# Row sums one image earlier, whole-image loads and a joined store in a gated grid convolution

### Which function is being tuned?

```python
def gate(v):                       # v: group norm of x, 32 groups of 4 channels
    y = v.mean(axis=(2, 3))
    return sigmoid(relu(y @ w_fc1.T) @ w_fc2.T)

def layer(x):
    xg = gn(x) * gate(gn(x))[:, :, None, None]
    xw = xg.reshape(b, c, n).transpose(0, 2, 1) @ gcn_w
    # every pixel: itself, the pixel above and the one to the left,
    # each weighted by rsqrt(degree of source) * rsqrt(degree of target)
    agg = segment_sum(xw[:, src, :] * norm[None, :, None], dst)
    return x + (agg + gcn_b).transpose(0, 2, 1).reshape(b, c, h, w)
```

### What does the change do?

Four things change. First, VectorE's row sums: in iteration t, `sum_rows` was called for image t+1 near the start; it is now called for image t+2, after the variance (image 1 is handled once in iteration 0). `sum_rows(t)` itself is as before: it sums the last row of image t and the first row of image t+1, and waits for both images. Second, the shift of image t+1 is mixed as one more column of the statistics of image t, so that its own matmul is dropped from the loop. Third, images from 2 on are loaded whole, by one transfer that waits for both stores of the image four earlier; thirds 1 and 2 are stored by one transfer, issued in the next iteration; the parameters are loaded by the load queue. Fourth, the addition of one in the gate goes from VectorE to ScalarE, and several steps of ScalarE and VectorE change places.

```diff
         def wait_x(engine, t, j):
-            engine.wait_ge(x_in[t % SLOTS][j], 16 * (t // SLOTS + 1))
+            if in_thirds(t):
+                engine.wait_ge(x_in_third[t][j], 16)
+            else:
+                engine.wait_ge(x_in[t % SLOTS], 16 * (t // SLOTS + (0 if in_thirds(t % SLOTS) else 1)))
...
+            def load(t):
                 if t >= SLOTS:
-                    sp.wait_ge(out_stored[j], 16 * (t - SLOTS + 1))
-                sp.dma_start(x_third(t, j, 0, TPIX),
-                             x_dram[t, :, j * TPIX:(j + 1) * TPIX]).then_inc(x_in[t % SLOTS][j], 16)
+                    sp.wait_ge(out_stored[0], 16 * (t - SLOTS + 1))
+                    sp.wait_ge(out_stored[1], 16 * (t - SLOTS + 1))
+                sp.dma_start(x_third(t, 0, 0, PIX), x_dram[t, :, :]).then_inc(x_in[t % SLOTS], 16)
...
             def exp_gate(t):
                 act.wait_ge(gate_mixed, t + 1)
                 nc.scalar.activation(of(expz, t), mixed(t, MIXED_GATE), ACT.Exp, scale=-1.0).then_inc(expz_ready, 1)
+                act.wait_ge(expz_ready, t + 1)
+                nc.scalar.activation(of(expz1, t), of(expz, t), ACT.Identity, bias=1.0).then_inc(expz1_ready, 1)
...
+            def store_rest(t):
+
+                for q in third_at(t, 1) + third_at(t, 2):
+                    wait_taken(act, t, q)
+                if t:
+                    act.wait_ge(out_stored[1], 16 * t)
+                act.dma_start(out_dram[t, :, TPIX:PIX], x_third(t, 1, 0, 2 * TPIX)).then_inc(out_stored[1], 16)
...
             for t in range(IMAGES):
                 soon, later = t + 1 < IMAGES, t + 2 < IMAGES
+                if t:
+                    take(t - 1, 8)
+                take_bias(t)
                 if soon:
-                    take(t, 0)
-                    seed(t, 3)
                     square(t + 1, 2)
+                if t:
+                    store_rest(t - 1)
+                take(t, 0)
+                seed(t, 3)
+                if soon:
                     square(t + 1, 3)
                     take(t, 2)
                     take(t, 3)
...
                     if later:
                         square(t + 2, 0)
-                    store(t, 1)
                     scale_weights(t + 1)
-                    take(t, 8)
                     if later:
                         square(t + 2, 1)
-                    store(t, 2)
-                    take_bias(t + 1)
...
-            add_left(0, 1, 0, TROWS)
+            add_up(1, 0)
             for t in range(LAST):
-                add_up(t + 1, 0)
-                sum_rows(t + 1)
-                start_top(t + 1)
+                add_left(t, 1, 0, TROWS)
                 take(t, 1)
+                if t == 0:
+                    sum_rows(1)
                 add_up(t + 1, 1)
                 add_up_and_left(t + 1)
                 take(t, 4)
+                start_top(t + 1)
                 take_var(t + 1)
+                if t + 2 < IMAGES:
+                    sum_rows(t + 2)
                 take_dev(t + 1)
                 refine_rstd(t + 1)
                 end_top(t + 1)
                 take(t, 7)
                 scale_gate(t + 1)
-                add_left(t + 1, 1, 0, TROWS)
+                if t + 2 < IMAGES:
+                    add_up(t + 2, 0)
...
             def mix_stats(t):
...
-                pe.wait_ge(rows_summed, 2 * (t + 1))
+                pe.wait_ge(rows_summed, 2 * t + (2 if t in (0, LAST) else 3))
...
-                nc.tensor.matmul(ps_mean[:, 0:STATS], mean_mix[:, :], stat(t, 0, STATS), start=True,
+                columns = STATS if t in (0, LAST) else STATS + 1
+                nc.tensor.matmul(ps_mean[:, 0:columns], mean_mix[:, :], stat(t, 0, columns), start=True,
                                  stop=True).then_inc(stats_mixed, 1)
...
-                if t + 2 < IMAGES:
-                    after[5, 1] = lambda: mix_shift(t + 2)
```

More of the change, by code:

```diff
@@ L121, in gated_grid_gcn @@
         first_rows_in = sem("first_rows_in")
-        x_in = [[sem(f"x_in{n}_{j}") for j in range(THIRDS)] for n in range(SLOTS)]
+        x_in_third = [[sem(f"x_in_third{n}_{j}") for j in range(THIRDS)] for n in range(2)]
+        x_in = [sem(f"x_in{n}") for n in range(SLOTS)]
         out_stored = [sem(f"out_stored{j}") for j in range(THIRDS)]
@@ L144, in gated_grid_gcn @@
         expz_ready = sem("expz_ready")
+        expz1_ready = sem("expz1_ready")
         gate_steps = sem("gate_steps")
@@ L169, in x_rows, with in_thirds @@
             return x_third(t, 0, row * W, n * W).rearrange("p (r w) -> p r w", w=W)
+        def in_thirds(t):
+            return t < 2
         def wait_x(engine, t, j):
-            engine.wait_ge(x_in[t % SLOTS][j], 16 * (t // SLOTS + 1))
+            if in_thirds(t):
+                engine.wait_ge(x_in_third[t][j], 16)
+            else:
+                engine.wait_ge(x_in[t % SLOTS], 16 * (t // SLOTS + (0 if in_thirds(t % SLOTS) else 1)))
         def s_third(t, j, first, n):
@@ L212, in _, with load_third @@
         def _(sp):
-            def load(t, j):
+            def load_third(t, j):
+                sp.dma_start(x_third(t, j, 0, TPIX),
+                             x_dram[t, :, j * TPIX:(j + 1) * TPIX]).then_inc(x_in_third[t][j], 16)
+            def load(t):
                 if t >= SLOTS:
-                    sp.wait_ge(out_stored[j], 16 * (t - SLOTS + 1))
-                sp.dma_start(x_third(t, j, 0, TPIX),
-                             x_dram[t, :, j * TPIX:(j + 1) * TPIX]).then_inc(x_in[t % SLOTS][j], 16)
+                    sp.wait_ge(out_stored[0], 16 * (t - SLOTS + 1))
+                    sp.wait_ge(out_stored[1], 16 * (t - SLOTS + 1))
+                sp.dma_start(x_third(t, 0, 0, PIX), x_dram[t, :, :]).then_inc(x_in[t % SLOTS], 16)
             FIRST = TPIX // 2
             sp.dma_start(x_third(0, 0, 0, FIRST), x_dram[0, :, 0:FIRST]).then_inc(first_rows_in, 16)
-            sp.dma_start(x_third(0, 0, FIRST, TPIX - FIRST), x_dram[0, :, FIRST:TPIX]).then_inc(x_in[0][0], 16)
-            for n in range(1, IMAGES * THIRDS):
-                load(n // THIRDS, n % THIRDS)
+            sp.dma_start(x_third(0, 0, FIRST, TPIX - FIRST), x_dram[0, :, FIRST:TPIX]).then_inc(x_in_third[0][0], 16)
+            load_third(0, 1)
+            load_third(0, 2)
+            for dst, src in ((fc1, fc1_dram), (fc2, fc2_dram), (gcn_w, gcn_w_dram), (gcn_b, gcn_b_dram), (eye, eye_dram)):
+                sp.dma_start(dst[:, :], src).then_inc(params_in, 16)
+            for j in range(THIRDS):
+                load_third(1, j)
+            for t in range(2, IMAGES):
+                load(t)
         @block.scalar
@@ L227, in take_shift @@
             def take_shift(t):
-                act.wait_ge(shift_mixed, t + 1)
-                nc.scalar.activation(of(shift, t), mixed(t, MIXED_SHIFT), ACT.Identity,
+                if t < 2:
+                    act.wait_ge(shift_mixed, t + 1)
+                else:
+                    act.wait_ge(stats_mixed, t)
+                    act.wait_ge(var_ready, t)
+                nc.scalar.activation(of(shift, t), mixed(t, MIXED_SHIFT) if t < 2 else ps_mean[:, STATS:STATS + 1], ACT.Identity,
                                      scale=2.0 * PIX / W).then_inc(shift_ready, 1)
@@ L267, in exp_gate @@
                 nc.scalar.activation(of(expz, t), mixed(t, MIXED_GATE), ACT.Exp, scale=-1.0).then_inc(expz_ready, 1)
+                act.wait_ge(expz_ready, t + 1)
+                nc.scalar.activation(of(expz1, t), of(expz, t), ACT.Identity, bias=1.0).then_inc(expz1_ready, 1)
             def scale_weights(t):
-                act.wait_ge(gate_steps, t * 3 + 3)
+                act.wait_ge(gate_steps, t * 2 + 2)
                 if t >= 2:
@@ L299, in store @@
                         wait_taken(act, t, q)
-                    if t and part == 0:
+                    if t and j < 2 and part == 0:
                         act.wait_ge(out_stored[j], 16 * t)
@@ L303, in store @@
                     act.dma_start(out_dram[t, :, at:at + n], x_third(t, 0, at, n)).then_inc(out_stored[j], 16)
+            def store_rest(t):
[4 more added lines that the diff above has]
+                act.dma_start(out_dram[t, :, TPIX:PIX], x_third(t, 1, 0, 2 * TPIX)).then_inc(out_stored[1], 16)
             act.dma_start(mean_mix[:, :], mean_mix_dram).then_inc(mean_mix_in, 16)
-            for dst, src in ((fc1, fc1_dram), (fc2, fc2_dram), (gcn_w, gcn_w_dram), (gcn_b, gcn_b_dram), (eye, eye_dram)):
-                act.dma_start(dst[:, :], src).then_inc(params_in, 16)
             nc.scalar.preload_act_table_set("natural_log_exp_and_others")
@@ L312, in _ @@
             take_moments(0)
+            guess_rstd(0)
             take_shift(1)
-            guess_rstd(0)
             seed(0, 0)
@@ L317, in _ @@
             exp_gate(0)
-            square(1, 0)
             act.wait_ge(params_in, N_PARAMS)
             scale_weights(0)
+            square(1, 0)
             square(1, 1)
-            take_bias(0)
```

(44 more changed lines are left out.)

### Where does the old version spend its time?

One profiled execution on the slowest core, in us unless ns is written; L12 is line 12 of the kernel. 1 busy time (PEld: TensorE's weight loads), 2 busy tenths in 40 slices (PEclk: granted clock), 3 DMA queues, 4 the chain that ended last, 5 costly groups with the idle time before them and its releaser, 6 DMA issues. The chain is left out here.

```text
span 754.5 us, 8013 instructions
## 1 busy us (share of the span) xinstructions
PE 717.4 (95%) x1848; PEld 321.0 (43%) x1848; DVE 710.9 (94%) x780; ACT 654.7 (87%) x990; POOL 393.4 (52%) x549
## 2 busy tenths in 40 slices
PE   2699999999999999999999999999999999999996
PEld 0344444444444444444444444444444444444442
DVE  5889999999999999999999999999999999999995
ACT  5688998888998888998888998888998898998872
POOL 1935556445556445555445555445555446555461
PEclk9999999999999999999999999999999999999999
DMA  9999999999999999999999999999999999998547
GB/s 357 428 412 404 421 415 422 416 418 417 421 406 424 404 429 419 417 407 423 403 428 423 422 415 406 429 421 408 424 408 426 412 421 399 419 420 359 251 178 324
DMA packets 28990, 302.84 MB, mean 401 GB/s; under 512 B 3344, under 2 KB 3984, under 8 KB 4624
## 3 DMA queue, kind: packets, MB, share of 16 engines
q1 hardware_dynamic: 13968, 151.00, 49.1%
q10 hardware_dynamic: 14976, 151.33, 47.7%
HBM read 151.32 MB, written 150.99 MB: 401 GB/s over the span
## 5 line engine op out<-in xcount | busy, mean ns | idle before, releaser
L667 PE MATMUL ps<-s_ring,w_scaled 128*128 128x512 f32 x1152 | 554.7, 608 | 0.4 <-issue 0.4
L242 ACT ACTIVATE junk<-x_slots,shift 128x1536 bf16<-128x1536 f32 x192 | 301.2, 1569 | 7.9 <-DMA x_slots<-in_x 1.8
L667 PEld LDWEIGHTS ps<-s_ring,w_scaled 128*128 128x128 f32 x1152 | 205.1, 191 | 211.3 <-issue 209.2
L292 ACT ACTIVATE x_slots<-ps,bias 128x1024 f32<-128x1024 f32 x189 | 204.9, 1100 | 13.6 <-PE ps L667 5.6
L501 DVE TENSOR_TENSOR s_ring<-s_ring,x_slots 128x1425 f32<-128x1425 f32 (+2 forms) x96 | 214.1, 2231 | 0.0
L490 DVE SCALAR_TENSOR_TENSOR s_ring<-x_slots 128x2976 f32<-128x2976 f32 x64 | 211.2, 3300 | 2.6 <-DMA x_slots<-in_x 2.6
L670 PE MATMUL ps<-x_slots,w_plus_eye 128*128 128x512 f32 x372 | 189.9, 592 | 0.0
L427 POOL TENSOR_TENSOR s_ring<-s_ring,edge 128x64 f32<-128x64 f32 x32 | 104.9, 3277 | 134.4 <-DVE s_ring L501 134.4
L523 DVE SCALAR_TENSOR_TENSOR x_slots<-ps,bias,x_slots 128x1024 f32<-128x1024 f32 x99 | 126.2, 1276 | 4.7 <-PE ps L667 4.7
L510 DVE SCALAR_TENSOR_TENSOR s_ring<-x_slots 128x3072 f32<-128x3072 f32 x32 | 109.9, 3434 | 0.5 <-DMA x_slots<-in_x 0.5
L670 PEld LDWEIGHTS ps<-x_slots,w_plus_eye 128*128 128x128 f32 x372 | 70.7, 190 | 88.9 <-issue 88.9
(11 more groups left out here) (52 smaller groups left out, 348.0 us busy)
## 6 DMA issues: line engine op xcount, KB each, us to landing
x_slots<-in_x SPq DMA_DIRECT2D x95, 1536.0 KB, 11.4
out<-x_slots ACTq DMA_DIRECT2D x95, 1536.0 KB, 11.5
x_slots<-in_x SPq DMA_DIRECT2D x2, 768.0 KB, 5.9
out<-x_slots ACTq DMA_DIRECT2D x3, 512.0 KB, 4.3
fc<-in_fc ACTq DMA_DIRECT2D x2, 64.0 KB, 8.9
mean_mix<-in_mean_mix ACTq DMA_DIRECT2D x1, 64.0 KB, 5.2
gcn_w<-in_gcn_w ACTq DMA_DIRECT2D x1, 64.0 KB, 14.1
eye<-in_eye ACTq DMA_DIRECT2D x1, 64.0 KB, 20.1
```

What stands on the lines that cost most here:

```text
L242: nc.scalar.activation(junk[:, :], x_third(t, 0, h * HPIX, HPIX), ACT.Square, bias=of(shift, t), accum_out=stat(t, SQUARES + h)).then_inc( ...
L292: nc.scalar.activation(x_chunk(t, q), ps_chunk(q), ACT.Identity, bias=of(bias, t)).then_inc(act_took, 1)
L667: last = nc.tensor.matmul(bank, w_scaled[t % 2][:, :], s_third(t, j, pixel, BANK), start=how != SEEDED, stop=how != MIXED, skip_group_chec ...
```

### How fast was the old version?

| | |
|---|---|
| time, median of 3 runs | 756.0 us (755.76 to 756.82) |
| the profiled execution's own time | 756.27 us |
| its span | 754.5 us |
| TensorE matmul busy | 717.4 us, 95% |
| VectorE busy | 710.9 us, 94% |
| ScalarE busy | 654.7 us, 87% |
| GpSimd busy | 393.4 us, 52% |
| bytes moved by DMA | 302.84 MB, mean 401 GB/s |
| load queue, store queue (share of 16 DMA engines) | 49.1%, 47.7% |

### What did the forecast say?

A store-and-load loop inside each iteration was taken to bound the kernel: image 3 landing at about 50 us, 28 periods of about 36 us (1008 us), then 7 us and three images at 22.5 us; predicted 1125 us, range 1040 to 1205.

### Did it help?

The kernel now needs 50.0% more time.

The changed kernel takes 1135.19 us, the median of 6 runs (1131.78 to 1135.70), against 756.04 us before (755.52 to 756.82). The ratio is 1.5005, with a 95% interval of 1.4989 to 1.5021: it takes half as long again. The profiled execution has a span of 1131.5 us, against 754.5 us.

A forecast was written before the change was run, and what follows sets the result against it.

The forecast's parts named there:

- The loop's length: Per-iteration chain of steps, store of image t-1, load of image t+3 into its slot, and round trips: about 36 us.
- 10 us of steps: From a load's end to the store's issue: row sums through weight scaling about 6.6 us, then ScalarE's work; about 10 us.
- 7.5 us for the store: Storing thirds 1 and 2 of an image, 3.15 MB at about 420 GB/s: 7.5 us.
- 15 us for the load: Loading a whole image, 4.72 MB, with the first third's store, 1.57 MB, beside it: 15 us.
- two round trips of 2 us: Start and landing of the loop's transfers, two round trips estimated at 2 us each.
- 50 us at the head: Time before the loop begins to cost: image 3 has landed at about 50 us.
- 1008 us for 28 periods: Images 4 to 31 each pay the loop of about 36 us: 28 periods, 1008 us.
- 74.5 us at the end: What follows the 28 periods: the rest at 7 us and three images at 22.5 us.
- ScalarE's steps: After weight scaling, ScalarE squares (1.75 us), takes a chunk and the bias, and issues the store; about 3.4 us.
- The small savings: Shift's own matmul, VectorE's addition and the 0.36 us guess wait removed: about half a microsecond a period, only partly allowed by DMA.
- The best case named on the other side: Load lands before the row sums need it: period about 22.4 us, total 748 us; chance of faster 0.04.
- the DMA limit: DMA engines, full at 408 GB/s in a middle period, would allow a period of about 22.4 us.

### Why was the prediction right, and which of its terms were not?

Main cause: the changed kernel closes a loop. In iteration t its row sums (VectorE's sums of the last row of image t+2 and the first row of image t+3) need the first row of image t+3. That image is now loaded whole into the slot of image t-1, and may start only when thirds 1 and 2 of image t-1 are stored, which is done in iteration t as well. So every iteration holds a store, a load and the steps between them one after the other: 35.90 us for one period (the row sums at 50.90 us and, 28 periods later, at 1056.11 us) against 22.65 us before. 28 times the difference is 371 us of the 377 us by which the span grew. With the first row summed one iteration later, and all else of the change left in, the kernel took 771.19 us; with the loads in thirds again, and all else left in, 776.71 us. So both the early first row and the whole loads are needed to close the loop within one iteration. With either taken back, the chain closes over two iterations instead: with the first row late, two such stores that follow from one another start 46.74 us apart, 23.4 us for each iteration. That the stores leave late is the third condition, and it was tested only in part: with third 1 alone stored in its own iteration again the period fell to 32.94 us and the time to 1049.25 us, in one run; no run stored all thirds in their own iteration.

Point by point:

- That the loop exists, and that 28 periods pay it, was read from the code and came true. In the trace the row sums wait for loads 30 times, 330.5 us in all; two of these waits lie at the head.
- The loop's length was forecast as about 36 us and is 35.90 us; that the numbers came so close is in part luck. The terms of the forecast, 10 us of steps, 7.5 us for the store, 15 us for the load and two round trips of 2 us, add up to 36.5 us, not 36 us. And 50 us at the head, 1008 us for 28 periods and 74.5 us at the end are 1132.5 us, which was put down as 1125 us. Without both roundings the sum would have been 1146.5 us, 1% above the measured 1135.19 us.
- The terms were less exact than their sum. In one period of the trace, from the load's end at 552.63 us to the store's issue at 563.30 us, 10.7 us pass; 10 us were forecast. The store takes 10.89 us there and 8.7 us in the median, against 9.5 us forecast with its round trip. The load takes 14.22 us there and 16.1 us in the median, against 17 us with its round trip. Store and load together take 25.1 us there, against 26.5 us. So the transfers were priced over 1 us too high and the steps 0.7 us too low.
- Inside the 10.7 us two errors cancel in part. From the scaled weights to the store I counted ScalarE's steps in full, about 3.4 us. The trace shows 2.7 us, from the end of the scaling at 560.56 us to 563.30 us, because these steps overlap a little. From the row sums to the end of the scaling, on the other side, 7.8 us pass, and 6.6 us were forecast. The chain's matmuls ran slower there, which the sum did not contain, though it was named beside it. The hidden and gate steps (the two small matmuls that lead to the gate) and the chunk between them take 0.58 + 1.92 + 1.71 + 0.23 = 4.4 us in the chain of the changed kernel; with the first row summed late, the same four pieces take 0.38 + 0.97 + 0.86 + 0.13 = 2.3 us. That is 2.1 us of each period.
- The start and the end fit: image 3, the last that needs no freed slot, was forecast to land at about 50 us, and the row sums that need it run at 50.90 us; from the last waiting row sums to the end 75.4 us pass, and 74.5 us were forecast.
- The small savings are there, but cannot be seen in the time. VectorE waits for ScalarE's first guess at the inverse deviation for 0.6 us in all, where it waited 11.5 us, and is busy 7.4 us less. None of it counts while each iteration waits some 11 us for a load.
- The best case named on the other side, that the load is early enough and the time 748 us, was not reached by any variant: 771.19 us was the lowest. The prediction took the DMA limit as the only floor left. With the first row late, the load comes just when it is asked for, and 26.2 us of waits for loads remain.

The Trainium skill's page "DMA: Bandwidth & Descriptors" (Anatomy of one DMA) gives a transfer that GpSimd issues 2.0 us fixed and the bytes at 436 GB/s, from which 9.2 us is an estimate for 3,145,728 bytes. The trace's stores of that size, issued by ScalarE, take 8.7 us in the median and up to 10.9 us, on either side of it.

The same page of the Trainium skill (Rules for kernel authors) advises to issue a transfer early and wait for it late. The runs agree: moving only the place where the first row is asked for, by most of an iteration, took 364 us away.

### What carries over to other kernels?

For each buffer slot, write down the iteration in which the last store leaves it and the iteration in which the first reader of the next load asks for it. If both fall into the same iteration, store, load and the steps between them stand in a row, whatever the bandwidth; a small reader (here a sum over 96 values) closes such a loop as well as a large one. Larger transfers move both ends at once, since a slot is freed only when all of it is stored and a load is there only when all of it has landed, so the distance has to be counted again when transfers are joined or readers are moved ahead. A distance of one iteration can still be short: here the chain of store, load and steps then took 46.7 us over two iterations, where two periods of the kernel before took 45.3 us.

### What did the runs show of the hardware?

The granted TensorE clock follows the loop. In a stretch of full work of the changed kernel, 12.60 us long, it is 1.00, that is 2.4 GHz; in the wait for the load, 11.10 us with TensorE busy for only 1.61 us of them, the mean is 0.71; and in the 3.80 us after it, when small matmuls on the statistics and a chunk come, it is 0.50, that is 1.2 GHz. Thus the work on the loop that comes right after the wait runs at the lower level: four TensorE pieces take 4.4 us there, and 2.3 us with the first row summed late, 2.1 us more in each period. The Trainium skill's page "TensorE: Matmul & The Clock Gate" (Part 1: The HAM clock gate) says that the default state is throttled and that activity releases the throttle. The trace agrees with that: 0.50 right behind 11.10 us of little work, 1.00 in the stretch of full work. Over the whole execution the mean granted clock is 0.839, against 0.999 before and 0.998 with the first row summed late.

A transfer's time in the loop depends on its company. In the changed kernel a load of 4,608 KB took 14.22 us beside 0.63 MB of the store queue's bytes, and 16.13 us beside 1.51 MB; with the first row summed one iteration later, one took 19.80 us beside 3.60 MB.
